# Feed-forward layer norm by a centring matmul, its square on ScalarE, its shift folded into the first product's bias

## The diff under test

Centring becomes one matmul with `center_w`, the identity minus 1/128, and its result stays in PSUM: ScalarE squares it from there, the variance goes to the next 128 columns of the same bank, and VectorE scales it from PSUM straight into `f_x`. Beta is not added; `W1` times beta is computed once a layer by six matmuls of one column, added to `b1`, and used as the bias of the gelu and of the gating. In the weights, the halves of `W1` are padded from 341 to 384 columns. The root mean square of the last attention's key norm moves from bank `f1` to `f0`.

```diff
-                def mean(s):
+                def center(s):
                     pe.wait_ge(S["attended"], s + 1)
-                    f = claim("f1", S["centered"], s + 1)
-                    nc.tensor.matmul(f[:, 0:P], mean_w[:, :], xf[:, tile_of(s % TILES)], start=True, stop=True).then_inc(S["mean_done"], 1)
+                    if s == 0:
+                        pe.wait_ge(S["constants_done"], 4)
+                    f = claim("f1", S["normed"], s + 1)
+                    nc.tensor.matmul(f[:, 0:P], center_w[:, :], xf[:, tile_of(s % TILES)], start=True, stop=True).then_inc(S["centered"], 1)
                 def variance(s):
                     pe.wait_ge(S["squared_c"], s + 1)
-                    f = claim("f1", S["var_logged"], s + 1)
-                    nc.tensor.matmul(f[:, 0:P], mean_w[:, :], cent2[:, :], start=True, stop=True).then_inc(S["var_done"], 1)
+                    nc.tensor.matmul(bank["f1"][:, P:2 * P], mean_w[:, :], cent2[:, :], start=True, stop=True, skip_group_check=True).then_inc(S["var_done"], 1)
+                def bias_products(s):
+                    if s % TILES == 0:
+                        f, w1 = claim("f0", S["bias_done"], s // TILES + 1), tail_of(s, W1_AT, 6 * P)
+                        for j in range(6):
+                            last = nc.tensor.matmul(f[:, j:j + 1], w1[:, j * P:(j + 1) * P], layer_col(s, 1), start=True, stop=True, skip_group_check=True)
+                        last.then_inc(S["bias_mm"], 1)
                 def hidden(s, name, lo, read, done):
-                    pe.wait_ge(S["f_x_done"], s + 1)
-                    f, w1 = claim(name, S[read], s + 1), tail_of(s, W1_AT, 2 * HID)
+                    pe.wait_ge(S["normed"], s + 1)
+                    f, w1 = claim(name, S[read], s + 1), tail_of(s, W1_AT, 6 * P)
...
-                    at(mean, p - 3)
+                    at(center, p - 3)
                     at(turn_probs, p - 2, 1, "g0")
+                    at(bias_products, p - 3)
                     at(project, p, 2, "g1")
                     at(variance, p - 3)
...
+                def square_centered(s):
+                    act.wait_ge(S["centered"], s + 1)
+                    after(act, S["var_done"], s)
+                    nc.scalar.activation(cent2[:, :], bank["f1"][:, 0:P], ACT.Square).then_inc(S["squared_c"], 1)
...
                     at(keep_probs, p - 2, 0)
+                    at(square_centered, p - 3)
                     at(inverse_norms, p - 1, 0)
...
-                        last = nc.scalar.activation(gate[0:size, j, :], bank["f0"][0:size, j * P:(j + 1) * P], ACT.Gelu, bias=layer_col(s, 6 + j, size))
+                        last = nc.scalar.activation(gate[0:size, j, :], bank["f0"][0:size, j * P:(j + 1) * P], ACT.Gelu, bias=hidden_bias[0:size, s // TILES % 2, 3 + j:4 + j])
...
-                def center(s):
-                    dve.wait_ge(S["mean_done"], s + 1)
-                    nc.vector.tensor_tensor(cent[:, :], xf[:, tile_of(s % TILES)], bank["f1"][:, 0:P], ALU.subtract).then_inc(S["centered"], 1)
-
-                def square_centered(s):
-                    dve.wait_ge(S["centered"], s + 1)
-                    after(dve, S["var_done"], s)
-                    nc.vector.tensor_tensor(cent2[:, :], cent[:, :], cent[:, :], ALU.mult).then_inc(S["squared_c"], 1)
+                def add_bias(s):
+                    if s % TILES == 0:
+                        dve.wait_ge(S["bias_mm"], s // TILES + 1)
+                        at_col = s // TILES * LAYER_COLS + 3
+                        nc.vector.tensor_tensor(hidden_bias[:, s // TILES % 2, :], bank["f0"][:, 0:6], cols[:, at_col:at_col + 6], ALU.add).then_inc(S["bias_done"], 1)
 
                 def scale_centered(s):
                     dve.wait_ge(S["rstd_done"], s + 1)
-                    nc.vector.scalar_tensor_tensor(out=f_norm[:, :], in0=cent[:, :], scalar=layer_col(s, 0), in1=rstd[:, :], op0=ALU.mult, op1=ALU.mult).then_inc(S["normed"], 1)
-
-                def shift_centered(s):
-                    dve.wait_ge(S["normed"], s + 1)
                     after(dve, S["gates_done"], s)
                     after(dve, S["values_done"], s)
-                    nc.vector.tensor_scalar(f_x[:, :], f_norm[:, :], layer_col(s, 1), None, ALU.add).then_inc(S["f_x_done"], 1)
+                    nc.vector.scalar_tensor_tensor(out=f_x[:, :], in0=bank["f1"][:, 0:P], scalar=layer_col(s, 0), in1=rstd[:, :], op0=ALU.mult, op1=ALU.mult).then_inc(S["normed"], 1)
...
-                    at(center, p - 3)
                     at(guard_norms, p - 1, 0)
-                    at(square_centered, p - 3)
                     at(sum_weights, p - 2)
+                    at(add_bias, p - 3)
                     at(scale_centered, p - 3)
-                    at(shift_centered, p - 3)
```

More of the change, by code:

```diff
@@ L67 @@
 COLS = COL_HALF + 2
-WO_AT, W1_AT, W2_AT = 0, PAIRS * C, PAIRS * C + 2 * HID
+WO_AT, W1_AT, W2_AT = 0, PAIRS * C, PAIRS * C + 2 * 3 * P
 TAIL = W2_AT + 3 * C
@@ L100, in program @@
         key_squares, key_norms = sb("key_squares", [P, 2, CHUNK]), sb("key_norms", [P, 2, CHUNK])
-        cent, cent2, rstd, f_norm, f_x = (sb(n, [P, P]) for n in ("cent", "cent2", "rstd", "f_norm", "f_x"))
+        cent2, rstd, f_x, center_w = (sb(n, [P, P]) for n in ("cent2", "rstd", "f_x", "center_w"))
         a_mix, a_cent, a_sq, a_rstd = (sb(n, [P, P]) for n in ("a_mix", "a_cent", "a_sq", "a_rstd"))
@@ L105, in program @@
         gamma, rest = sb("gamma", [P, PAIRS]), sb("rest", [P, 2])
+        hidden_bias = sb("hidden_bias", [P, 2, 6])
         raw_x, drive, state, mixed = (probs[:, k // 2, (k % 2) * CHUNK:(k % 2 + 1) * CHUNK] for k in range(4))
@@ L148, in program @@
             "split_high split_low table_done scored top_done subtracted exp_done total_done rtotal_done "
-            "attended mean_done centered squared_c var_done var_logged rstd_done normed f_x_done gates_done values_done gelu_done gated_done down_done out_done "
+            "attended centered squared_c var_done var_logged rstd_done normed bias_mm bias_done gates_done values_done gelu_done gated_done down_done out_done "
             "a_mixed a_normed a_sq2 a_ms a_ms_logged a_rms a_scaled "
@@ L407, in gates @@
                 def gates(s):
-                    hidden(s, "f0", HID, "gelu_done", "gates_done")
+                    hidden(s, "f0", 3 * P, "gelu_done", "gates_done")
                 def values_of(s):
@@ L432, in key_mean_square @@
                 def key_mean_square(t):
-                    token_mean("f1", a_sq[:, :], (S["a_sq2"], t + 1), (S["a_ms_logged"], t + 1), "a_ms")
+                    token_mean("f0", a_sq[:, :], (S["a_sq2"], t + 1), (S["a_ms_logged"], t + 1), "a_ms")
                 def key_products(t, g):
@@ L685, in deviation @@
                     after(act, S["normed"], s)
-                    inverse_root(rstd[:, :], bank["f1"][:, 0:P], EPS_LN, (S["var_logged"], s + 1), S["rstd_done"])
+                    inverse_root(rstd[:, :], bank["f1"][:, P:2 * P], EPS_LN, (S["var_logged"], s + 1), S["rstd_done"])
                 def keep_values(s, z):
@@ L722, in gelu @@
                     act.wait_ge(S["gates_done"], s + 1)
+                    if s % TILES == 0:
+                        act.wait_ge(S["bias_done"], s // TILES + 1)
                     after(act, S["gated_done"], s)
                     for j, size in enumerate(HID_CHUNKS):
-                        last = nc.scalar.activation(gate[0:size, j, :], bank["f0"][0:size, j * P:(j + 1) * P], ACT.Gelu, bias=layer_col(s, 6 + j, size))
+                        last = nc.scalar.activation(gate[0:size, j, :], bank["f0"][0:size, j * P:(j + 1) * P], ACT.Gelu, bias=hidden_bias[0:size, s // TILES % 2, 3 + j:4 + j])
                     last.then_inc(S["gelu_done"], 1)
@@ L735, in key_root @@
                     act.wait_ge(S["a_normed"], t + 1)
-                    inverse_root(a_rstd[:, :], bank["f1"][:, 0:P], EPS_RMS, (S["a_ms_logged"], t + 1), S["a_rms"])
+                    inverse_root(a_rstd[:, :], bank["f0"][:, 0:P], EPS_RMS, (S["a_ms_logged"], t + 1), S["a_rms"])
                 def square_keys(t, g):
@@ L881, in small @@
                     nc.vector.tensor_copy(mask[:, :, :], mask_f).then_inc(S["constants_done"], 1)
+                    nc.vector.tensor_scalar(center_w[:, :], ident[:, :], 1.0 / C, None, ALU.subtract).then_inc(S["constants_done"], 1)
                     g = lambda k: cols[:, COL_GAMMA + k * PAIRS:COL_GAMMA + (k + 1) * PAIRS]
@@ L1025, in gate_values @@
                     dve.wait_ge(S["values_done"], s + 1)
+                    if s % TILES == 0:
+                        dve.wait_ge(S["bias_done"], s // TILES + 1)
                     after(dve, S["down_done"], s)
                     for j, size in enumerate(HID_CHUNKS):
-                        last = nc.vector.scalar_tensor_tensor(out=gated[0:size, j, :], in0=bank["f1"][0:size, j * P:(j + 1) * P], scalar=layer_col(s, 3 + j, size), in1=gate[0:size, j, :],
```

(5 more changed lines are left out.)

## The program it belongs to

```python
def ffn_layer(x, g, bln, W1, b1, W2, b2):
    mu = x.mean(-1, keepdims=True)
    var = ((x - mu) ** 2).mean(-1, keepdims=True)
    xn = (x - mu) / jnp.sqrt(var + 1e-05) * g + bln
    hg = xn @ W1 + b1
    a, gate = jnp.split(hg, 2, -1)
    return a * jax.nn.gelu(gate, approximate=False) @ W2 + b2
for i in range(DEPTH):                      # DEPTH = 6
    x = attn_layer(shift_tokens(x), Wqkv[i], q_scale[i], k_scale[i], Wo[i]) + x
    x = ffn_layer(shift_tokens(x), ln_g[i], ln_b[i], W1[i], b1[i], W2[i], b2[i]) + x
```

## Where the time went without the edit

| | before |
|---|---|
| time, median of 3 (lowest, highest) | 609.41 us (609.02, 612.62) |
| profiled execution: time of its slowest core, which is the span of the profile | 608.7 us |
| spans of the 8 cores | 601.5 to 608.7 us |
| mean granted TensorE clock, die 0 and die 1 | 0.985, 0.984 |
| TensorE (PE) busy | 531.1 us, 87% |
| weight loads (PEld) busy | 403.7 us, 66% |
| VectorE (DVE) busy | 479.2 us, 79% |
| ScalarE (ACT) busy | 429.6 us, 71% |
| GpSimd (POOL) busy | 327.0 us, 54% |

### One profiled run, no edit

The page is one execution under the profiler, slowest core; times in us unless marked ns, Lnnn a source line. Parts: engine busy times, 40 slices in busy tenths (PEclk is TensorE's granted clock), DMA queues, the critical chain, the costliest instruction groups (busy, mean ns, idle before and its releaser), DMA issues. The chain is left out here.

```text
span 608.7 us, 18711 instructions; the slowest of 8 cores (601.5 to 608.7 us)
## 1 busy us (share of the span) xinstructions
PE 531.1 (87%) x7284; PEld 403.7 (66%) x7284; DVE 479.2 (79%) x903; ACT 429.6 (71%) x844; POOL 327.0 (54%) x302
## 2 busy tenths in 40 slices
PE   4488998997999989899998999899998887699995
PEld 1356777775777767787777777677777754455553
DVE  3588999998799999999999999999997642322236
ACT  2356887777777788777987778887776686576653
POOL 8487676456654667645775549754542200554420
PEclk9999999999899999999999999999999999799997
DMA  8722225214251142521334223332321000000000
GB/s 173 263 62 72 71 71 167 59 40 125 70 167 46 38 141 71 167 53 50 121 83 155 72 51 117 105 116 71 72 88 33 1 2 0 0 2 1 2 1 9
DMA packets 19958, 45.74 MB, mean 75 GB/s; under 512 B 4256, under 2 KB 5664, under 8 KB 18336
## 3 DMA queue, kind: packets, MB, share of 16 engines
q1 hardware_dynamic: 19872, 44.55, 26.4%
HBM read 20.03 MB, written 0.13 MB: 33 GB/s over the span
## 5 line engine op out<-in xcount | busy, mean ns | idle before, releaser
L1262 POOL TENSOR_TENSOR qk<-qk,rnorm 128x512 f32<-128x512 f32 x96 | 99.4, 1043 | 127.2 <-ACT rnorm L681 124.5
L1256 POOL TENSOR_TENSOR qk<-qk,sine 128x512 f32<-128x512 f32 x96 | 123.2, 1283 | 28.3 <-DVE sine L948 28.3
L322 PE MATMUL ps_gg<-w_split,xs_high 128*128 128x512 f32 x144 | 70.2, 487 | 5.6 <-issue 2.7
L627 ACT ACT_TABLE_LOAD x53 | 68.0, 1283 | 1.7 <-PEq L1384 0.7
L944 DVE TENSOR_TENSOR qk<-ps_gg,table 128x512 f32<-128x512 f32 x96 | 63.7, 664 | 6.0 <-ACT square L672 6.0
L672 ACT ACTIVATE square<-ps_gg 128x512 f32<-128x512 f32 x96 | 54.9, 589 | 17.9 <-PE ps_gg L324 17.8
L948 DVE TENSOR_TENSOR sine<-ps_gg,table 128x512 f32<-128x512 f32 x96 | 64.7, 674 | 0.0
L953 DVE TENSOR_REDUCE norm<-square 128x8 f32<-128x512 f32 x96 | 62.8, 675 | 0.7
L324 PE MATMUL ps_gg<-w_split,xs_low 128*128 128x512 f32 x144 | 58.7, 408 | 0.0
L323 PE MATMUL ps_gg<-w_split,xs_high 128*128 128x512 f32 x144 | 58.4, 406 | 0.0
L330 PE MATMUL ps_gg<-ident,qk 128*128 128x128 f32 x384 | 56.6, 280 | 0.6 <-ACT v L694 0.3
(11 more groups left out here) (191 smaller groups left out, 1205.4 us busy)
## 6 DMA issues: line engine op xcount, KB each, us to landing
v_block<-v SPq DMA_DIRECT2D x144, 128.0 KB, 2.4
raw<-in_wqkv SPq DMA_DIRECT2D x6, 1536.0 KB, 7.7
tail<-in_tail SPq DMA_DIRECT2D x6, 1045.0 KB, 8.7
v_block<-v SPq DMA_DIRECT2D x84, 64.0 KB, 2.0
raw<-in_wqkv SPq DMA_DIRECT2D x3, 512.0 KB, 8.5
qks<-in_qks SPq DMA_DIRECT2D x6, 128.0 KB, 6.2
tail<-in_last SPq DMA_DIRECT2D x1, 704.0 KB, 5.2
rope<-in_rope SPq DMA_DIRECT2D x1, 512.0 KB, 8.6
```

Source lines behind the costliest of these rows:

```text
L322: nc.tensor.matmul(g, xs_high[:, s % 2, :], weights(s, 0)[:, part], start=True, stop=False)
L627: nc.scalar.preload_act_table_set(name)
L1256: nc.gpsimd.tensor_tensor(qk[:, s % 2, c, :], qk[:, s % 2, c, :], sine[:, c, :], ALU.add).then_inc(added[c], 1)
L1262: nc.gpsimd.tensor_tensor(part, part, rnorm[:, s % 2, c, :].unsqueeze(2).to_broadcast([P, 8, E]), ALU.mult).then_inc(scaled[c], 1)
```

## Measured

The edit saved 3.5% of the run time.

| | before | after |
|---|---|---|
| time, median (lowest, highest) | 610.47 us of 4 (609.02, 612.62) | 589.16 us of 4 (587.92, 589.90) |
| ratio after / before | | 0.9646, 95% interval 0.9615 to 0.9677 |
| profiled execution: span of the slowest core | 608.7 us | 586.7 us |
| spans of the 8 cores | 601.5 to 608.7 us | 582.5 to 586.7 us |

The changed kernel is faster by 21.3 us, 3.5%. The median of before has one run more than the table ahead of the prediction, made beside the changed kernel. In a few executions, not counted in any median here, the cores of one die showed a lower granted clock and took longer.

What follows compares the result with a forecast made beforehand. The prediction took TensorE, busy for 87% of the span, to bound the slots. From 609.4 us it took 23 for the ended wait, added 2 for the square and 8 for bias products: 596.4, said as 597 us, range 590 to 606.

Steps and rivals of the forecast that it cites:

- TensorE bounds the slots: All slots: TensorE, busy for 87% of the span, sets the pace, idling 0.95 us a slot at the feed-forward's first product.
- The new scaling: VectorE's scaling into `f_x`, reading PSUM like the gating operation: sized at 0.35 us.
- the wait at the first product: TensorE's wait for `f_x` at the feed-forward's first product, 18.1 us in 19 slots: claimed to go entirely.
- the size of the gain: TensorE's ended wait for `f_x`, 0.95 us in each of 24 slots: 23 us saved.
- The bias products: Six more matmuls once a layer on TensorE, estimated at 1.4 us: 8 us added in six layers.
- The 2 us for ScalarE's square: The square on ScalarE adds about 0.3 us a slot ahead of the gelu; counted as 2 us in all.
- The rival: ScalarE, not TensorE, paces the slots: the freed 23 us come to nothing, about 624 us; chance of slower 0.07.

## Review

### Why the prediction was wrong

The forecast was 597 us with a range of 590 to 606 us; the kernel takes 589.2 us. The direction held, and so did the mechanism of the gain; its size was too small, and a cost that was counted did not appear.

The main cause of the gain is that scaling and shifting no longer wait for GpSimd. With all their inputs in SBUF they took 1.28 and 1.08 us a slot, ending when the GpSimd operation beside them ended; alone, with GpSimd idle, the same operations took 0.35 and 0.29 us. The kernel before, changed only so that the inverse root and the scaled tile lie in PSUM and each of the two operations reads one input from there (and, for that, in where and when two banks are reused), took 583.8 us against 611.2 us, and a plain slot, the third or fourth of a layer, went from 18.32 to 16.93 us; the whole change gives 17.03. The fused shift, the centring by matmul and the square on ScalarE add nothing to this: together they change the 23 slots between the first and the last write of `xa` by -0.2 us (378.3 us without them, 378.1 with them and without the bias products). Every sum of 23 slots here takes each slot from the core on which it was shortest.

Point by point:

- That TensorE bounds the slots, with one wait of 0.95 us for the feed-forward's input, was half of it. VectorE was busy for 17.48 of 18.32 us, and its way from the inverse root through the two held operations to the rotations paced the slot as well. With the changed kernel's input as early as ever, but 2.4 us of idle sums behind it on VectorE, TensorE's first product waited for nothing, and yet the slot took 18.52 us and the kernel 620.9 us.
- The new scaling was sized at 0.35 us; it takes 0.351 us. That the wait at the first product goes entirely was right as well: 18.1 us in 19 slots became 0.0.
- The step that failed is the size of the gain, 24 slots x 0.95 = 23 us, taken from TensorE's recorded wait at one place. With one input of each operation in PSUM and nothing else, the 23 slots went from 407.0 to 378.3 us, 28.7 us: 1.38 us for each of the first 20, and 1.1 us for the last three together, as in the last two of the 24 slots nothing had been held.
- In the changed kernel a plain slot shortened by 1.29 to 1.31 us and the second of a layer by 1.73 us. In the third slot of a layer TensorE's first product starts 1.09 us earlier after `xa` (6.69 instead of 7.78 us). That is more than the recorded wait of 0.93 us, because without a wait it starts 0.16 us before the recorded end of the matmuls ahead of it. A further 0.2 us comes where the second half of the attention's output is turned: TensorE waits there for VectorE's rotations, 0.46 us before and 0.26 us after, and those come earlier too.
- The bias products were sized at 8 us and cost 8.0: with them left out, the first slot of a layer fell from 18.89 to 17.56 us, six times.
- The 2 us for ScalarE's square were not there. The square moved by itself into the kernel before cost 2.3 us over the 23 slots, but in the changed kernel the square, the centring by matmul and the fused shift together cost 1.1 us in the first 20 slots (341.1 to 342.2 us) and gave back 1.3 us in the last three (37.2 to 35.9 us). What the square alone costs there is open.
- Sum of the 23 slots: 407.0 - 28.7 for the end of the hold, + 6.6 for the bias products of five layers, - 0.2 for the rest, gives the changed kernel's 384.7 us. In the terms of the forecast: 596.4 us, + 1.1 for a median of before that ended at 610.5 us, - 5.7 for the gain, - 2.2 for the square and what came with it, gives 589.6 us; measured were 589.2. The slots fell by 22.3 us and the medians by 21.3 us; the stops of TensorE told of below, and a start that took 76 to 84 us up to the first write of `xa` on different cores of the six profiles, are larger than what is left.
- The rival, that ScalarE paces the slots and the kernel ends at 624 us, did not come true: ScalarE is busy for 13.7 of 17.0 us in a plain slot.

### What to carry to other kernels

Look for VectorE operations that take several times their usual length and end together with a GpSimd row; if all their inputs lie in SBUF, put one into PSUM before moving or fusing any work. Do not size such a gain by the one wait that it ends: compare the whole slot, the busy share of every engine in it, and the next wait on the same engine, and count only the slots in which the GpSimd row stands beside it (22 of 24 here). Work taken off an engine ahead of the point at which it waits anyway is worth nothing (here 0.29 us of 0.29).

### What the runs showed of the hardware

Reading PSUM costs little where nothing holds the operation: the shift took 0.286 us from SBUF with GpSimd idle and 0.351 us from PSUM, whether GpSimd ran or not (0.349 to 0.353 us in 24 slots).

TensorE stops now and then in the middle of a group of matmuls, with no wait that the profile shows, in a slot in which a layer's weights are loaded. Core 2 of before, TensorE alone (start, duration, and in brackets the idle time):

```profile
148.39 0.48 PE L347 MATMUL ps_s<-kT,qT 64*32 64x64 f32 x33
151.97 0.46 PE L347 MATMUL ps_s<-kT,qT 64*32 64x64 f32 x31 [3.10 <-issue]
```

Stretches around it (columns: stretch, its length, busy time and instructions of PE, PEld, DVE, ACT, POOL, granted clock, DMA share, GB/s):

```profile
149.00:152.00 3.00, 0.03 (x5) 0.03 (x6) 1.84 (x4) 0.34 (x1) 3.00 (x4) 1.00 0.10 39
152.00:154.00 2.00, 2.00 (x38) 1.64 (x39) 1.43 (x2) 0.60 (x1) 1.85 (x2) 0.71 0.04 8
154.00:156.00 2.00, 2.00 (x8) 1.69 (x7) 1.02 (x1) 1.60 (x3) 0.45 (x1) 0.50 0.00 0
```

The granted clock was 1.00 until then, 2.4 GHz, and 0.50 after it, 1.2 GHz. The slot took 22.3 instead of 18.3 us. On core 7 of the same execution a stop of 2.84 us in the same place, behind which the granted clock stayed at 1.00, made the slot 20.4 us. Every kernel has such stops, on some cores and not on others. In the run without bias products, the stops of 2.10 and 2.93 us on cores 4 and 2 both fell behind the 13th of 64 matmuls of the same group, so the place belongs to the program; the length varies.

The traces point to late instructions. The page of before has a DMA queue for them:

```profile
q8 instruction: 59, 0.97, 0.7%
```

That is one packet of 16 KB for about 247 of TensorE's 14568 instructions. On core 2 of before a packet started at 149.56 and TensorE went on at 151.97; on core 7 it was 150.03 and 152.54. In all six profiles, of the 38 stops of 1 us or more between 60 and 450 us that the profile puts down to nothing, every one ended 2.2 to 2.7 us after the start of such a packet, however long it had lasted (1.0 to 3.4 us); a packet starts about every 10 us. Why the packet came late isn't isolated. On core 2 it started as the weights' transfer ended (DMA share 0.98 from 148 to 149 us, 0.29 from 149 to 150), which would fit a fetch that waited behind them.

The Trainium skill, Runtime: NRT & Kernel Launch, "Instruction fetch mechanics", says that an engine's instructions are streamed in blocks of 16 KiB by DMA and that the cost at a boundary is mostly hidden. The traces agree on the blocks; at these places the cost was not hidden, 1.0 to 3.4 us.
